# A recommender tower on one core: a ninth table kept on chip for two blocks, shared buffers, no warming matmuls

### What does this kernel compute?

```python
e = jnp.stack([tbl_0[ids[:, 0]], tbl_1[ids[:, 1]], ...
], axis=1)                                           # 2048 x 26 x 128
combined = jnp.concatenate([e, dense[:, None, :]], axis=1)
interact = jnp.einsum('bfd,bgd->bfg', combined, combined)
z = interact[:, _TRIU_I, _TRIU_J]                    # 2048 x 351
h = jnp.concatenate([z, dense], axis=1)              # 2048 x 479
h = jnp.maximum(h @ W_top1 + b_top1, 0.0)            # 512
h = jnp.maximum(h @ W_top2 + b_top2, 0.0)            # 256
y = h @ W_top3                                       # 1
```

### What was edited?

Table 20 is put on chip as well. In blocks 3 and 5 it is looked up there (as a ninth table, behind the eight others, beside tile 1 of blocks 2 and 4) and not gathered; in the other six blocks it is gathered as before. Its load, the copy of its high part and the subtraction for its low part are done in blocks 1 and 2. To make room, several things share memory: one `z` for both tiles lies in the grams, half of the first layer's results lies in `zT_hi` and `zT_lo`, the numbers lie in `rows_by_row`, and table 11's neighbour in the list (table 10) is loaded into the place that the third table leaves, after the numbers are stored. The 28 matmuls of zeros at the start go. The number of lookup parts behind each gram group goes from two (and four behind the last) to three, until they are used up, in all blocks.

```diff
     LOOKUPS = [[5, 16], [1, 2], [7, 8], [10, 11]]
+    NINTH, NINTH_BLOCKS = 20, [3, 5]
...
+    def filled_of(g, s):
+        return [f for f in GROUPS[g] if not (f == NINTH and s in NINTH_BLOCKS)]
...
     def gathers_of(s, t, part):
-        return [f for g in PARTS[part] for f in GROUPS[g] if f != NF and not by_row(s, t, f)]
+        return [f for g in PARTS[part] for f in filled_of(g, s) if f != NF and not by_row(s, t, f)]
...
-    WARM = 28
+    def hots_of(s):
+        return NO + (s in NINTH_BLOCKS)
...
-        table_hi = sb("table_hi", [RP, NO, CH, D], f32r)
-        table_lo = sb("table_lo", [RP, NO, CH, D], f32r)
+        table_hi = sb("table_hi", [RP, NT, CH, D], f32r)
+        table_lo = sb("table_lo", [RP, NT, CH, D], f32r)
...
-        z = scratch[:, RING * SB:].rearrange("p (t n) -> p t n", t=2)
+        z = grams.rearrange("p f q -> p (f q)")[:, 0:ZC * ZK]
...
-        h1 = sb("h1", [P, N1 // P, SB], f32r)
-        h1_lo = sb("h1_lo", [P, N1 // P, SB], f32r)
+        h1_first = sb("h1_first", [P, 2, SB], f32r)
+        h1_lo_first = sb("h1_lo_first", [P, 2, SB], f32r)
+        h1 = [h1_first[:, :, :], zT_hi[:, 1:ZC, :]]
+        h1_lo = [h1_lo_first[:, :, :], zT_lo[:, 1:ZC, :]]
+        ident_r = zT_lo[:, 1, 0:P]
...
+            for k in [*range(NO - 2), NO - 1]:
...
             sp.wait_ge(ids_ready, 1)
-            sp.dma_start(ids_dram, ids_rows[0:SUPER * NT, :]).then_inc(ids_stored, 16)
+            sp.dma_start(ids_dram, ids_rows[0:SUPER * NI, :]).then_inc(ids_stored, 16)
+            sp.wait_ge(lo_ready, ROWS_PLACES + 1)
+            load_table(NO - 2)
...
+                if batch == LAST_TABLE:
+                    sp.wait_ge(w2_lo_ready, 1)
+                    load_table(NO)
                 load_rows(batch)
...
             def gram_beside_lookups(s, phase, t):
-                parts = [(k, n) for k in range(t * NO // 2, (t + 1) * NO // 2) for n in range(4)]
+                parts = [(k, n) for k in range(t * HALF, HALF if t == 0 else hots_of(s + 1)) for n in range(4)]
+                each = (len(parts) + GP - 2) // GP
                 gram(s, phase, t, (0,))
                 for g in range(1, GP):
                     gram(s, phase, t, (g,))
-                    for k, n in parts[2 * (g - 1):2 * g if g < GP - 1 else len(parts)]:
+                    for k, n in parts[each * (g - 1):each * g if g < GP - 1 else len(parts)]:
                         lookup_part(s + 1, k, n)
...
-            pe.wait_ge(zeros_made, 1)
-            for _ in range(WARM):
-                pe.matmul(gramp[1][:, 0:P], zeros[:, :], zeros[:, :], start=True, stop=True)
...
+                    if s + 1 == NINTH_BLOCKS[0]:
+                        act.wait_ge(table_loaded[NO], 32)
+                        copy(table_hi[:, NO], table_raw[NO]).then_inc(hi_ready, 1)
...
+                    if s + 1 in NINTH_BLOCKS:
+                        drain_lookup(s + 1, after, 4)
...
-                if s > 0:
-                    dve.wait_ge(z_filled, s * 2 + t - 1)
+                if s + t > 0:
+                    dve.wait_ge(z_filled, s * 2 + t)
...
                 build(s + 1, 7)
+                if s + 1 in NINTH_BLOCKS:
+                    if s + 1 == NINTH_BLOCKS[0]:
+                        dve.wait_ge(hi_ready, NO + 1)
+                        dve.tensor_tensor(table_lo[:, NO], table_raw[NO], table_hi[:, NO], ALU.subtract).then_inc(lo_ready, 1)
+                    build(s + 1, 8)
                 pack(s, 1)
```

More of the change, by code:

```diff
@@ L63, in dlrm_tower @@
     BY_ROW, BY_ROW_TILES = 9, [(2, 1), (3, 1), (4, 1), (5, 1), (6, 1), (7, 1)]
-    SECOND_WEIGHTS = 2
+    SECOND_WEIGHTS, LAST_TABLE = 2, 4
     def by_row(s, t, f):
@@ L81, in dlrm_tower @@
     NG, NO = len(GATHERED), len(ONEHOT)
-    NT = NO + 1
+    TABLES = ONEHOT + [NINTH]
+    NT = len(TABLES)
+    NI = NT + 1
     ROWS = tables[ONEHOT[0]].shape[0]
@@ L88, in dlrm_tower, with hot, groups_of, pair @@
     NL = len(LOOKUPS)
-    AT = [sum(len(x) for x in LOOKUPS[:g]) for g in range(NL)]
-    WARM = 28
+    LOOKUPS = LOOKUPS + [[NINTH]]
+    AT = [sum(len(x) for x in LOOKUPS[:g]) for g in range(NL + 1)]
+    def hots_of(s):
+        return NO + (s in NINTH_BLOCKS)
+    def hot(s, k):
+        return sum(hots_of(u) for u in range(s)) + k
+    def groups_of(s):
+        return NL + (s in NINTH_BLOCKS)
+    def pair(s, g):
+        return sum(groups_of(u) for u in range(s)) + g
     HOTS = 3
@@ L124, in dlrm_tower @@
     assert QG * 4 * GC <= 512
-    assert sorted(ONEHOT + SLOTS) == list(range(F)) and all(tables[f].shape[0] == ROWS for f in ONEHOT)
+    assert sorted(ONEHOT + SLOTS) == list(range(F)) and all(tables[f].shape[0] == ROWS for f in TABLES)
     ROWT = [[("rows", t, g) for g in range(len(GROUPS))] for t in range(2)]
@@ L149, in dlrm_tower @@
         gather_ids = sb("gather_ids", [P, TILES, NF], i32)
-        ids_rows = sb("ids_rows", [P, SB], fp16)
-        row_ids = sb("row_ids", [SUPER * NT, 2, P], i32)
+        row_ids = sb("row_ids", [SUPER * NI, 2, P], i32)
         rows_by_row = sb("rows_by_row", [P, 2, D], fp32)
+        ids_rows = rows_by_row[:, 1].bitcast(fp16)
         minus_row = sb("minus_row", [P, 1], fp32)
@@ L156, in dlrm_tower @@
         ident16 = sb("ident16", [P, P], fp16)
-        zeros = sb("zeros", [P, P], fp16)
-        ident_r = sb("ident_r", [P, P], f32r)
-        table_hi = sb("table_hi", [RP, NO, CH, D], f32r)
-        table_lo = sb("table_lo", [RP, NO, CH, D], f32r)
-        ids_all = sb("ids_all", [P, NL, 2, SB], fp16)
+        table_hi = sb("table_hi", [RP, NT, CH, D], f32r)
+        table_lo = sb("table_lo", [RP, NT, CH, D], f32r)
+        ids_all = sb("ids_all", [P, NT, SB], fp16)
         onehot = sb("onehot", [RP, HOTS, CH // 2, SB], f32r)
@@ L167, in dlrm_tower @@
         slots_flat = [features[:, i].rearrange("p c f -> p (c f)") for i in range(RING)]
-        ids_half = slots_flat[0][:, 0:SB // 2].bitcast(fp16).rearrange("p (t k) -> p t k", t=2)[:, :, 0:SUPER * NT]
-        scratch = sb("scratch", [P, RING * SB + 2 * ZC * ZK], fp32)
+        ids_half = slots_flat[0][:, 0:SB // 2].bitcast(fp16).rearrange("p (t k) -> p t k", t=2)[:, :, 0:SUPER * NI]
+        scratch = sb("scratch", [P, RING * SB], fp32)
         denseT = scratch[:, 0:RING * SB].rearrange("p (r n) -> p r n", r=RING)
-        z = scratch[:, RING * SB:].rearrange("p (t n) -> p t n", t=2)
         gram_sb = sb("gram_sb", [P, 2, F, QUADS], fp32)
         grams, gramsT = gram_sb[:, 0], gram_sb[:, 1]
-        zT_hi = sb("zT_hi", [ZK + 1, ZC, SB], f32r)
-        zT_lo = sb("zT_lo", [ZK + 1, ZC, SB], f32r)
-        h1 = sb("h1", [P, N1 // P, SB], f32r)
-        h1_lo = sb("h1_lo", [P, N1 // P, SB], f32r)
+        z = grams.rearrange("p f q -> p (f q)")[:, 0:ZC * ZK]
+        zT_hi = sb("zT_hi", [P, ZC, SB], f32r)
+        zT_lo = sb("zT_lo", [P, ZC, SB], f32r)
+        h1_first = sb("h1_first", [P, 2, SB], f32r)
[3 more added lines that the diff above has]
+        ident_r = zT_lo[:, 1, 0:P]
         w2_hi = sb("w2_hi", [P, N1 // P, N2], f32r)
@@ L194, in dlrm_tower @@
                      + [place(slots_flat[2], n) for n in range(SLOT_PLACES)]
-                     + [place(scratch[:, RING * SB + 2 * ZC * ZK - CH * D:], 0),
+                     + [place(slots_flat[2], 0),
                         place(gram_sb[:, :, :, :].rearrange("p a f q -> p (a f q)"), 0)])
-        assert len(table_raw) == NO and DENSE_SLOT * D >= ROWS_PLACES * CH * D
+        table_raw.append(place(stage[:, :, :].rearrange("p a b -> p (a b)"), 0))
+        assert len(table_raw) == NT and DENSE_SLOT * D >= ROWS_PLACES * CH * D
         w1z_hi = sb("w1z_hi", [ZK + 1, ZC, N1], f32r)
@@ L200, in dlrm_tower @@
         w1d = sb("w1d", [P, N1], fp32)
-        ids_dram = nc.dram_tensor("ids_dram", (SUPER * NT, SB), fp16, kind="Internal").ap()
+        ids_dram = nc.dram_tensor("ids_dram", (SUPER * NI, SB), fp16, kind="Internal").ap()
         lookp = [pb(f"lookp{i}", [P, 512], fp32) for i in range(2)]
@@ L206, in dlrm_tower @@
         mlpp = pb("mlpp", [P, 2, 512], fp32)
-        idsp = mlpp[0:SUPER * NT, 0, 0:P].bitcast(fp16)
+        idsp = mlpp[0:SUPER * NI, 0, 0:P].bitcast(fp16)
         hi_copy = mlpp[0:RP, :, :]
@@ L223, in dlrm_tower @@
         gather_ids_loaded = sem("gather_ids_loaded")
-        table_loaded = [sem(f"table_loaded{k}") for k in range(NO)]
+        table_loaded = [sem(f"table_loaded{k}") for k in range(NT)]
         w1z_loaded = sem("w1z_loaded")
@@ L237, in dlrm_tower @@
         zeroed = sem("zeroed")
-        zeros_made = sem("zeros_made")
         ids_rows_zeroed = sem("ids_rows_zeroed")
@@ L292, in ids_half_of @@
         def ids_half_of(half):
-            return ids_all[0:RP, half * NL // 2:(half + 1) * NL // 2].rearrange("p g j c -> p (g j) c")
+            return ids_all[0:RP, half * HALF:(half + 1) * HALF + half]
         def spreads_until(s):
@@ L298, in spread_ids @@
         def spread_ids(eng, u, half):
```

(94 more changed lines are left out.)

### What did one profiled run look like?

The page is one execution under the profiler, slowest core; times in us unless marked ns, Lnnn a source line. Parts: engine busy times, 40 slices in busy tenths (PEclk is TensorE's granted clock), DMA queues, the critical chain, the costliest instruction groups (busy, mean ns, idle before and its releaser), DMA issues. The chain is left out here.

```text
span 381.1 us, 10329 instructions
## 1 busy us (share of the span) xinstructions
PE 362.8 (95%) x3020; PEld 350.8 (92%) x3020; DVE 254.2 (67%) x1262; ACT 237.3 (62%) x697; POOL 270.9 (71%) x289
## 2 busy tenths in 40 slices
PE   6899989999997999989998999999999999989897
PEld 4778979999997999989998999989999899989896
DVE  6799868668767567547685567666674577851345
ACT  5455587766765576655767467656767558656652
POOL 5777777777777777777777777777777777777500
PEclk9999999999999999999999999999999999999999
DMA  8974413422231322314131222313132231212100
GB/s 225 244 160 120 118 51 91 135 65 77 67 85 50 78 64 70 76 56 93 51 91 53 64 82 63 85 51 91 52 77 67 62 87 52 65 51 58 50 2 1
DMA packets 23139, 30.31 MB, mean 80 GB/s; under 512 B 12307, under 2 KB 16091, under 8 KB 23083
## 3 DMA queue, kind: packets, MB, share of 16 engines
q0 software_dynamic: 9024, 18.50, 18.8%
q1 hardware_dynamic: 6963, 7.17, 7.3%
q10 hardware_dynamic: 7096, 3.99, 3.5%
HBM read 29.59 MB, written 0.05 MB: 78 GB/s over the span
## 5 line engine op out<-in xcount | busy, mean ns | idle before, releaser
L417 POOL DMA_INDIRECT rows<-in_tbl,gather_ids x282 | 270.1, 958 | 88.2 <-issue 85.7
L975 DVE TENSOR_SCALAR onehot<-ids_all 125x128 fp32r<-125x128 f16 (+1 forms) x960 | 161.6, 256 | 42.4 <-PE lookp L464 38.5
L766 ACT ACTIVATE gram_sb<-gramp 27x104 f32<-27x104 f32 x490 | 121.8, 249 | 68.1 <-PE gramp L538 61.6
L538 PE MATMUL gramp<-features 128*123 128x104 f32 x992 | 122.3, 268 | 2.0 <-ACT features L766 1.8
L538 PEld LDWEIGHTS gramp<-features 128*123 128x123 f32 x992 | 116.1, 187 | 2.5 <-issue 2.5
L464 PE MATMUL lookp<-onehot,table_hi 125*128 125x256 f32 x512 | 91.6, 301 | 0.3
L464 PE MATMUL lookp<-onehot,table_lo 125*128 125x256 f32 x512 | 82.5, 284 | 0.0
L464 PEld LDWEIGHTS lookp<-onehot,table_hi 125*128 125x128 f32 x512 | 70.3, 192 | 2.3 <-DVE onehot L975 1.8
L464 PEld LDWEIGHTS lookp<-onehot,table_lo 125*128 125x128 f32 x512 | 71.0, 191 | 0.2
L982 DVE STREAM_TRANSPOSE gram_sb<-gram_sb 128x832 f32<-128x832 f32 (+2 forms) x18 | 17.1, 948 | 41.5 <-issue 29.5
L766 ACT ACTIVATE features<-lookp 128x512 f32<-128x512 f32 x32 | 26.2, 865 | 19.1 <-PE lookp L464 18.8
(11 more groups left out here) (116 smaller groups left out, 321.2 us busy)
## 6 DMA issues: line engine op xcount, KB each, us to landing
rows_by_row<-in_tbl SPq DMA_DIRECT2D x768, 0.5 KB
rows<-in_tbl,gather_ids POOLq DMA_INDIRECT x282, 2.5
ids_all<-ids_dram ACTq DMA_DIRECT2D x8, 250.0 KB
features<-in_tbl SPq DMA_DIRECT2D x4, 448.0 KB
ids_all<-ids_dram ACTq DMA_DIRECT2D x8, 125.0 KB
rows<-in_tbl SPq DMA_DIRECT2D x2, 448.0 KB
rows<-in_r_dense_x ACTq DMA_DIRECT2D x14, 64.0 KB
stage<-in_W_top SPq DMA_DIRECT2D x1, 512.0 KB, 4.0
```

Source lines behind the costliest of these rows:

```text
L417: pool.indirect_dma_start(rows[:, t, SLOTS.index(f), :], None, tables[f], bass.IndirectOffsetOnAxis(ap=gather_ids[:, s * 2 + t, f:f + 1], ...
L538: last = pe.matmul(bank[0:GW, q * 4 * GC:(q + 1) * 4 * GC], quad.rearrange("d j f -> d (j f)")[:, 0:GW], quad[:, :, 0:GC], start=True, sto ...
L766: return act.activation(o, i, ACT.Copy)
L975: last = dve.tensor_scalar(onehot[:, m % HOTS, c, at], ids_all[0:RP, g, j, at], float(half * CH // 2 + c), None, ALU.is_equal)
```

### What were the times without the change?

| | before |
|---|---|
| median of 3 runs | 383.22 us (382.44 to 383.53) |
| profiled execution, its own time | 382.98 us |
| its span in the trace | 381.1 us |
| TensorE matmuls busy | 362.8 us (95%) |
| VectorE busy | 254.2 us (67%) |
| ScalarE busy | 237.3 us (62%) |
| GpSimd busy | 270.9 us (71%) |
| granted TensorE clock | 1.00 throughout |

### What did the forecast say?

GpSimd and TensorE were taken to bound the kernel almost together, the end then following TensorE: 5.4 us of lookups less 0.7 us of transposes is 4.7 us, less 5.9 us of row waits is -1.2 us, giving 382.0 us (379.6 to 384.2).

### Faster or slower?

Change in run time: -0.62%.

The changed kernel takes 380.8 us (380.29 to 382.17), the kernel before 383.29 us in the same comparison. The ratio is 0.9938, with a 95% interval from 0.9925 to 0.995: by the ratio 2.4 us or 0.6% faster. The profiled execution took 380.86 us, its span is 379.1 us and the granted TensorE clock 1.00.

What follows compares the result with a forecast made beforehand.

Steps and rivals of the forecast that it cites:

- What sets the pace: Whole kernel: GpSimd's gathers and TensorE set the pace almost together; after the change the end follows TensorE, 1.2 us earlier.
- The credit from row waits: TensorE, 150 to 362 us: ten waits for gathered rows, 5.9 us together, about 0.6 us a tile, pay for the lookups.
- The price of the lookups: TensorE, blocks 2 and 4: 16 more lookup matmuls in each at 0.170 us, 5.4 us added.
- the four transposes that go: TensorE: four transposes fewer at 0.164 us each, 0.7 us saved.
- The way behind the last gram: Last gram through ScalarE's drain and VectorE's 0.95 us transpose: less cover, perhaps some tenths of a microsecond in a block.
- The slow case of 385.0 us: Uncovered way behind the last gram costs TensorE half a microsecond in each of seven blocks, 3.5 us not hidden by row waits.
- The rest of the change: Warming matmuls, later table 10 and shared buffers: nothing waits for them or their order already fits, so no cost.
- GpSimd's 5.0 us: GpSimd's gather stream: four gathers fewer at 1.26 us each could end it about 5.0 us earlier.

### Why was the prediction right in direction and too small in size?

The prediction was 382.0 us, 1.2 us faster, in a range from 379.6 to 384.2 us; the kernel took 380.8 us, 2.4 us faster. The main cause is the relief of GpSimd: with the lookups kept and the four gathers issued all the same the kernel took 383.62 us, against 383.26 us for the kernel before and 380.8 us for the changed one. The gain is smaller than the relief because the lookups put 3.8 us on TensorE, which sets the end of the changed kernel.

**What sets the pace.** The prediction said that GpSimd's gathers and TensorE set it almost together, and that the end would follow TensorE after the change. That was right. Before, TensorE waited ten times for rows from 150 to 362 us, 5.9 us in all; after, not once. The kernel ends 22.1 us behind GpSimd's last gather before the change and 23.8 us behind it after, so the last gather is no longer what the end hangs on. With the gathers left out and the lookups left out too the kernel took 379.4 us, 1.4 us less, and its trace ends 21.8 us behind the last gather: so in the changed kernel a TensorE that is more than about 1.4 to 2.0 us faster would be held up by GpSimd again. This margin is an estimate: 1.4 us is from six scattered runs (377.12 to 380.63 us), 2.0 us is 23.8 - 21.8 us, from one trace of each kernel.

**The credit from row waits.** The prediction took the 5.9 us of TensorE's waits for rows as the credit from which the lookups are paid. The five stretches of tile 0 in blocks 3 to 7, from the first transposes to the first grams, became 5.94 us shorter. As a sum the size was right, its parts and its place were not. The prediction spread 0.6 us over every tile, but nine of the ten waits stood in tile 0 of blocks 3 to 7 (two in each but block 5, which had one) and the tenth, 0.79 us, at the last tile. It does not matter here, as each extra lookup lies directly in front of such a tile 0. The nine recorded waits are 5.1 us together, less than what the stretches gave back (in block 4 1.17 against 1.53 us), while at the last tile other waits of 0.8 us came up and only 0.22 us were won. That both deviations cancel is luck.

**The price of the lookups: the term that was mis-sized.** The prediction divided the busy time of the lookup lines by their count, 174.1 / 1024 = 0.170 us, and so got 2.7 us for a table and block and 5.4 us for two. The timelines of block 2 show 1.92 us for one (16.44 us with the ninth table's 16 matmuls, 14.52 us without them), and those of block 4 show 1.91 us. The busy time of a line counts the pipelined end of its last matmul while the next line's first is already running. This kernel changes line or form after every four matmuls, so that end is counted again and again. The kernel before shows it too (start us, length us):

```profile
43.43 0.72 PE L464 MATMUL lookp<-onehot,table_hi 125*128 125x256 f32 x4
43.99 0.64 PE L464 MATMUL lookp<-onehot,table_lo 125*128 125x256 f32 x4
44.47 0.79 PE L538 MATMUL gramp<-features 128*123 128x104 f32 x6
```

Eight lookups from 43.43 to 44.47 us are 1.04 us by their starts, 0.130 us each, and 1.36 us by their lengths, 0.170 us each. Also the four transposes that go are 0.11 us each by their starts and not 0.164 us, 0.4 us together and not 0.7 us. The sum with 2 x 1.92 us and 0.4 us is 3.8 - 0.4 = 3.4 us, and 3.4 - 5.9 = -2.5 us. Measured: -2.4 us (in the profiled executions -2.6 us over the stretch that the sum is about, and -2.1 us at the end, as the changed kernel comes into it 0.46 us later).

The Trainium skill gives, in "TensorE: Matmul & The Clock Gate", section "Back-to-back issue gap", N / 2.4 + 2.5 ns from start to start for a matmul of N columns at the full clock by itself, and says that in pairs with a weight load both set the spacing. For 256 columns its formula gives an estimate of 109 ns. The trace shows mostly 116 to 121 ns in the steady stretches, with a weight load for each matmul: a little above the formula, and far from 170 ns.

**The way behind the last gram.** The prediction feared that in all blocks three lookup parts (a part is four matmuls) would follow each gram group and leave nothing behind the last, so that TensorE would stand while ScalarE and VectorE finish `z`. That was a misreading of the change, also in its description above: the number is (parts + 6) // 8, which is two for the 16 parts of an ordinary tile, with four behind the last group as before, and three only for the 20 parts beside the ninth table, where two remain behind the last. The less covered way exists in two blocks and not in seven. There it costs 0.28 us each: TensorE waits 0.6 us for `z` in all, and in the same tiles row waits of 1.0 and 0.8 us are gone. The slow case of 385.0 us, half a microsecond in each of seven blocks, rested on this reading; added to the expected 382.0 us its 3.5 us would have given 385.5 us.

**The rest of the change.** The prediction said that the shared buffers, the later load of table 10 and the missing matmuls of zeros at the start cost nothing. Without the ninth table and with all the rest the kernel took 383.56 us, a ratio of 1.0004 (0.9991 to 1.0016); with the zeros put back into the changed kernel it took 380.75 us. Both agree, to within the intervals. The rest is what makes room for the ninth table, not a gain of its own.

**What of GpSimd's 5.0 us arrived.** Four gathers at 1.26 us should end GpSimd's stream 5.0 us earlier. The last gather starts at 355.24 instead of 359.07 us, 3.8 us earlier: the mean spacing of the others rose from 1.263 to 1.267 us, 1.1 us over 277 of them, and the first starts 0.14 us later. Why the spacing rose is open. More bytes cross the DMA queues in the changed kernel, 31.01 instead of 30.31 MB, but the traced execution of the kernel without gathers and lookups moved the same 31.01 MB at 1.260 us, so the bytes alone do not explain it.

A new wait of 1.69 us in block 1 costs nothing at the end. The load of the second layer's weights is issued 0.9 us later (69.24 instead of 68.31 us) and the gathered rows of that tile may land behind it; that this order is the cause was not shown. The changed kernel with the zeros put back issues that load at 69.01 us, has no wait there (it waits 1.2 us more in block 2) and took 380.75 us, so the wait is worth nothing at the end. By the grams of block 2, TensorE waits for GpSimd in both kernels, and the changed one is only 0.5 us behind the kernel before.

```profile
76.41 0.63 PE L540 MATMUL gramp<-ident,rows 128*128 128x128 f32 x4 [1.69 <-DMA rows<-in_tbl,gather_ids]
```

### What carries over to other kernels?

Where two engines set the pace together, moving work from one to the other gains only until the second becomes the pace: the waits of the second for the first are the credit, and the moved work is paid from it first. Here the credit was 5.9 us and the work 3.4 us (3.8 us of lookups less 0.4 us of transposes). To see which engine the end hangs on, compare the time from the last gather to the end: 22.1 us when GpSimd set it, 23.8 us when TensorE did. Price a pipelined matmul by the distance from start to start in the timeline, never by a line's busy time over its count, when groups of different operands alternate. Work out the integer formulas of a schedule change with the real sizes before costing it.

### What did the runs show of the hardware?

The first lookups of the kernel run at half pace although the profile gives the granted clock of these stretches as 1.00. Four matmuls of 256 columns take 0.86 us from start to start, 0.21 us each, and later 0.48 us. In the changed kernel TensorE is idle up to 5.21 us and the quick pace begins at 18.53 us:

```profile
16.82 1.05 PE L495 MATMUL lookp<-onehot,table_hi 125*128 125x256 f32 x4
17.68 1.03 PE L495 MATMUL lookp<-onehot,table_lo 125*128 125x256 f32 x4
18.53 0.65 PE L495 MATMUL lookp<-onehot,table_hi 125*128 125x256 f32 x4
19.02 0.64 PE L495 MATMUL lookp<-onehot,table_lo 125*128 125x256 f32 x4
```

With the 28 matmuls of zeros in front, in the kernel before, it begins at about 16.7 us:

```profile
15.84 1.05 PE L479 MATMUL mlpp<-table_hi,ident_r 125*125 125x512 f32 x2
16.69 0.71 PE L464 MATMUL lookp<-onehot,table_hi 125*128 125x256 f32 x4
17.24 0.64 PE L464 MATMUL lookp<-onehot,table_lo 125*128 125x256 f32 x4
```
